# A transformer block on eight cores: the fourth query projection as a plain 32-bit product of unsplit operands

**Trace summary.** How to read it: one execution, slowest core, us unless ns; L and a number is a source line. 1 busy time by engine, 2 the same in 40 slices (tenths; PEclk the granted TensorE clock), 3 DMA queues, 4 the chain that set the end, 5 groups by cost and what they waited for, 6 DMA issues and landing times.

```text
span 240.5 us, 4302 instructions; the slowest of 8 cores (240.0 to 240.5 us)
## 1 busy us (share of the span) xinstructions
PE 231.0 (96%) x1537; PEld 209.8 (87%) x1537; DVE 186.7 (78%) x282; ACT 152.5 (63%) x329; POOL 124.0 (52%) x126
## 2 busy tenths in 40 slices
PE   7999899999999999999999999999989999999990
PEld 2899799998998988998989999888869989999980
DVE  1577998889989989878989877858576468588664
ACT  3477878786587496595775767556724346666442
POOL 0039988899589769965986849523300000000003
PEclk9999999999999999999999999999999999999999
DMA  6998475153455625546445500299951137970002
GB/s 159 302 272 266 131 182 175 40 176 90 133 176 146 202 53 170 174 106 201 107 158 172 174 4 4 79 270 303 272 178 19 74 121 241 226 223 4 1 0 87
DMA packets 12117, 35.30 MB, mean 147 GB/s; under 512 B 1472, under 2 KB 1856, under 8 KB 12096
## 3 DMA queue, kind: packets, MB, share of 16 engines
q1 hardware_dynamic: 11952, 34.90, 48.7%
q10 hardware_dynamic: 144, 0.13, 0.2%
HBM read 34.50 MB, written 0.52 MB: 146 GB/s over the span
## 4 chain that ended last, share of the span: by engine, by line
PE 76%; DVE 11%; issue 5%; ACT 4%; DMA 2%; POOL 1%; ACTq 0%; DVEq 0%; POOLq 0%
PE ps_proj L425 9%; PE ps_proj L426 9%; PE ps_proj L427 9%; PE ps_scores L524 6%; PE ps_outs L427 5%; PE ps_outs L426 5%; PE ps_outs L425 5%; PE ps_proj L511 4%; DVE w_lo L1002 4%; PE ps_pt L534 3%; PE ps_scores L425 2%; PE ps_scores L426 2%; PE ps_scores L427 2%; PE ps_o L426 2%; PE ps_o L425 2%
## 5 line engine op out<-in xcount | busy, mean ns | idle before, releaser
L1002 DVE TENSOR_TENSOR w_lo<-w_raw,w_hi 128x1024 fp32r<-128x1024 f32 (+1 forms) x52 | 74.5, 1443 | 8.9 <-ACT w_hi L763 8.7
L763 ACT ACTIVATE w_hi<-w_raw 128x1024 fp32r<-128x1024 f32 (+2 forms) x57 | 52.6, 943 | 4.6 <-DMA w_raw<-weights 4.1
L929 POOL TENSOR_TENSOR swapped<-swapped,cos_sin 128x512 f32<-128x512 f32 (+1 forms) x24 | 29.9, 1244 | 35.2 <-ACT swapped L784 35.2
L425 PE MATMUL ps_proj<-x_hi,w_hi 128*128 128x256 f32 (+1 forms) x128 | 38.5, 301 | 0.9 <-DVE w_lo L1002 0.9
L798 ACT ACTIVATE probs<-ps_scores,neg_max 128x128 f32<-128x128 f32 x64 | 22.6, 366 | 25.3 <-DVE neg_max L1071 25.2
L426 PE MATMUL ps_proj<-x_lo,w_hi 128*128 128x256 f32 (+1 forms) x128 | 36.9, 289 | 0.0
L427 PE MATMUL ps_proj<-x_hi,w_lo 128*128 128x256 f32 (+1 forms) x128 | 36.9, 288 | 0.0
L963 POOL TENSOR_TENSOR rstd<-var_eps,minus_half 128x1 f32<-128x1 f32 x3 | 1.7, 556 | 60.9 <-DVE var_eps L1109 60.9
L955 POOL TENSOR_SCALAR_AFFINE_SELECT masked<-pt_hi 128x512 fp32r<-128x512 f32 x32 | 26.4, 846 | 12.5 <-ACT pt_hi L805 12.5
L945 POOL TENSOR_TENSOR q_rot<-by_cos,swapped 128x512 f32<-128x512 f32 x16 | 31.5, 1971 | 2.4 <-DVE by_cos L1048 0.3
L425 PEld LDWEIGHTS ps_proj<-x_hi,w_hi 128*128 128x128 f32 x128 | 24.1, 188 | 1.1 <-DVE w_lo L1002 1.1
(11 more groups left out here) (202 smaller groups left out, 613.3 us busy)
## 6 DMA issues: line engine op xcount, KB each, us to landing
w_raw<-weights SPq DMA_DIRECT2D x41, 512.0 KB, 4.1
w_raw<-weights SPq DMA_DIRECT2D x12, 256.0 KB, 3.8
w_raw_more<-weights SPq DMA_DIRECT2D x5, 512.0 KB, 7.7
w_raw_more<-weights SPq DMA_DIRECT2D x7, 320.0 KB, 4.5
x_raw<-x_cols SPq DMA_DIRECT2D x4, 384.0 KB, 5.9
w_raw<-weights SPq DMA_DIRECT2D x4, 320.0 KB, 7.5
w_raw_more<-weights SPq DMA_DIRECT2D x3, 256.0 KB, 5.2
rows<-x_rows SPq DMA_DIRECT2D x1, 512.0 KB, 4.9
```

Of the source, the lines that this page charges most:

```text
L425: pe.matmul(out_, a[0], b[0], start=start, stop=False)
L763: act.activation(w_hi[:, split_slot(chunk), 0:wide], raw_of(chunk, slice(0, wide)), ACT.Copy).then_inc(w_hi_done, 1)
L929: pool.tensor_tensor(part, part, table, ALU.mult).then_inc(by_sin_done, 1)
L1002: dve.tensor_tensor(out_, full, hi, ALU.subtract).then_inc(done, 1)
```

**Old kernel.**

| what | value |
|---|---|
| device time, median of 3 runs | 243.93 us (243.29 to 244.39) |
| profiled execution, its own time | 242.27 us |
| its span on the slowest core | 240.5 us (cores 240.0 to 240.5) |
| PE busy | 231.0 us (96%) |
| DVE busy | 186.7 us (78%) |
| ACT busy | 152.5 us (63%) |
| POOL busy | 124.0 us (52%) |
| chain that ended last | PE 76%, DVE 11%, issue 5%, ACT 4%, DMA 2% |
| granted TensorE clock, mean of core 3 | 0.998 |

**Reference program.**

```python
q = (x @ wq).reshape(B, S, 32, 128)      # this projection is what the change touches
k = (x @ wk).reshape(B, S, 8, 128)
v = (x @ wv).reshape(B, S, 8, 128)
q, k = _rope(q, pos), _rope(k, pos)
scores = einsum('bqhgd,bshd->bhgqs', qg, k) * sm_scale    # then masked to the window
attn = softmax(scores)
x = layernorm(x + (attn @ v) @ wo)
h1, h3 = lora(x, w1, A1, B1), lora(x, w3, A3, B3)
x = layernorm(x + lora(silu(h1) * h3, w2, A2, B2))
```

**Change tried.** The chunk ("q", 3) is no longer split. It is taken out of the plan of splits on ScalarE and VectorE, and its place in the split counters is skipped (`split_no`, `plain_no`). TensorE multiplies it as eight plain 32-bit products of 128 x 128 by 128 x 256, straight from the raw weights and the raw tokens, once the chunk has landed. The load that next uses its raw slot waits for this projection to be done, where it waited for the split.

```diff
--- before.py
+++ after.py
@@ -126,8 +126,10 @@
 STACKED = [c for c in CHUNKS if c[0] in ("lora_b", "lora_b2")]
 
 
+FIRST_CHUNKS = {-1: LEAD + 3}
 SPLIT_LIMITS = {-1: 6, 0: 2, 1: 2, 2: 2, 7: 2, UNITS - 1: 1}
-AFTER_FILL = [0, 1, 0, 1, 1, 1, 0]
+AFTER_FILL = [0, 1, 0, 1, 1, 0, 0]
+WHOLE_FILL = ("q", LEAD)
 
 
 def last_up(n):
@@ -143,10 +145,10 @@
     plan, c = {}, 0
     for u in range(-1, UNITS):
         plan[u] = []
-        while c < len(CHUNKS) and len(plan[u]) < SPLIT_LIMITS.get(u, 3):
+        while c < len(CHUNKS) and len(plan[u]) < SPLIT_LIMITS.get(u, 3) and c < FIRST_CHUNKS.get(u, len(CHUNKS)):
             if c >= SPLIT_SLOTS and last_use.get(CHUNKS[c - SPLIT_SLOTS], UNITS) >= u:
                 break
-            plan[u].append(CHUNKS[c])
+            plan[u] += [CHUNKS[c]] if CHUNKS[c] != WHOLE_FILL else []
             c += 1
     steps, by_step, step = ffn_steps(), {i: [] for i in range(HT)}, 0
     for chunk in CHUNKS[c:]:
@@ -328,9 +330,13 @@
             r = RAW_AT[CHUNK_NO[chunk]]
             return w_raw[:, r, cols] if r < RAW_SLOTS else w_raw_more[:, r - RAW_SLOTS, cols]
 
+        def split_no(chunk):
+
+            return len([c for c in CHUNKS[:CHUNK_NO[chunk]] if c != WHOLE_FILL])
+
         def plain_no(chunk):
 
-            return len([c for c in CHUNKS[:CHUNK_NO[chunk]] if c not in STACKED])
+            return len([c for c in CHUNKS[:CHUNK_NO[chunk]] if c not in STACKED and c != WHOLE_FILL])
 
         def stacked_no(chunk):
             return STACKED.index(chunk)
@@ -390,6 +396,8 @@
                 if before is None:
                     if c >= FIRST_FFN:
                         sp.wait_ge(scores_done, SCORES_BEFORE[RAW_AT[c]])
+                elif before == WHOLE_FILL:
+                    sp.wait_ge(fill_done, FILL_NO[WHOLE_FILL] + 1)
                 elif before in STACKED:
                     sp.wait_ge(stack_split, stacked_no(before) + 1)
                 else:
@@ -484,7 +492,7 @@
                 kind, f, chunk = fill[0], FILL_NO[fill], fill[:2]
                 ps = fill_bank(f)
                 if f < len(fills_of(-1)):
-                    pe.wait_ge(w_hi_done, CHUNK_NO[chunk] + 1)
+                    pe.wait_ge(w_hi_done, split_no(chunk) + 1)
                 else:
                     pe.wait_ge(w_split, plain_no(chunk) + 1)
                 wait_bank(f)
@@ -509,6 +517,17 @@
                             pe.wait_ge(w_split, plain_no(chunk) + 1)
                         for k, (a, b) in enumerate(operands):
                             mm = pe.matmul(ps[:, cols], a[a_part], b[b_part], start=(n, k) == (0, 0), stop=(n, k) == (2, KD - 1))
+                mm.then_inc(fill_done, 1)
+
+            def project_whole(fill):
+
+                f, c = FILL_NO[fill], CHUNK_NO[fill]
+                pe.wait_ge(w_loaded[RAW_AT[c]], 16 * RAW_USE[c])
+                wait_bank(f)
+                for h in range(2):
+                    for k in range(KD):
+                        mm = pe.matmul(fill_bank(f)[:, h * OWN:(h + 1) * OWN], raw_of(fill, slice((h * KD + k) * HEAD, (h * KD + k + 1) * HEAD)),
+                                       x_raw[:, k, WINDOW:SEEN], start=k == 0, stop=k == KD - 1)
                 mm.then_inc(fill_done, 1)
 
             def score(u):
@@ -704,7 +723,9 @@
                     turn_probs(u - 1)
                 score(u)
                 for fill in fills_of(u):
-                    if fill[0] != "v":
+                    if fill == WHOLE_FILL:
+                        project_whole(fill)
+                    elif fill[0] != "v":
                         project(fill)
                 for o in outs_of(u):
                     output([o], range(BLOCKS)).then_inc(out_done, 1)
@@ -1008,7 +1029,7 @@
             def split_w(chunk):
 
                 c, s = CHUNK_NO[chunk], split_slot(chunk)
-                dve.wait_ge(w_hi_done, c + 1)
+                dve.wait_ge(w_hi_done, split_no(chunk) + 1)
                 if chunk in STACKED:
                     second = slice(SECTION, 2 * SECTION)
                     cols = slice(0, WIDTH[chunk[0]])
```

**Outcome.** About level: a run takes 0.33% less time than it did.

The changed kernel takes 242.69 us (median of 14 runs, 241.63 to 243.28), the kernel before in the same sitting 243.53 us (14 runs, 242.78 to 244.39). The ratio is 0.9967, 95% interval 0.9954 to 0.9979: about 0.8 us faster. Executions in which the cores of one die or both were granted a lower clock, and which took 262 to 266 us, are left out of every time given here.

A forecast was written before the change was run, and what follows sets the result against it. The prediction took TensorE to bound this stretch, back to back except for two short idle spells behind VectorE. An earlier value projection saves about 0.5 us: 243.9 - 0.5 = 243.4 us, range 242.5 to 244.4.

The forecast's parts named there:

- The idle 0.90 us in front of the product: TensorE after unit 0's scores: its 0.90 us wait for the fourth query chunk's low half would be gone.
- The price of the plain product: Fourth query chunk on TensorE: 16 records at 0.218 us for 256 columns, about 3.5 us, priced from the scores.
- What the product costs more than the split form: Fourth query chunk on TensorE: about 3.5 us plain against about 3.1 us before.
- VectorE's cosine product moves up, and the value chunk's low half with it: On VectorE: cosine product at 25.92, not 26.77; value chunk's low half starts about 0.8 us earlier, there at about 29.3.
- where the value projection starts: On TensorE behind the plain product: start near 29.6 in place of 30.16, about 0.55 us saved.
- It stays saved to the end, and the later reload does no harm: Later work hangs on TensorE, so the saving stays; raw-buffer reload waits some 3 us later, data wanted tens of microseconds on.
- The slower rival, 0.30 us a record: Plain product nearer 0.30 us a record (4.8 us) and late reload disturbing loads: 245.3 us; chance of slower 0.07.
- The rival of a larger gain: VectorE's whole 1.9 us would count all the way: about 242.1 us; chance of faster 0.15.

**Why the prediction was right, and where a term was off.**

The forecast was 243.4 us in a range of 242.5 to 244.4, with most of the chance on a change within 0.5%. Measured were 242.69 us and a ratio of 0.9967 (0.9954 to 0.9979). The direction and the main mechanism held: a wait of TensorE goes, and the value chunk's low half comes earlier. The saving was put at 0.5 us and came out at 0.8 us. The time itself lies 0.7 us below the forecast, near the lower end of the range: 0.4 us of that is the starting point, 243.9 us from three runs where fourteen gave 243.5, and 0.3 us is the saving.

The main cause: TensorE's work at the start of the first attention unit is paced by VectorE, which makes the low half of the fourth query chunk and then, behind a cosine product and the row maxima, the low half of the value chunk. The change takes the first of the two away. Counted from the start of that unit's scores on core 3, the value chunk's low half ends at 4.54 us in place of 5.44, and the value projection starts at 4.59 us in place of 5.48. The plain product, which takes more of TensorE's time than the three split ones, fits into what were waits. From those scores to the transposes behind the value projection it takes 7.53 us in place of 8.42, and the rest of the span is unchanged (207.46 against 207.40 us).

- **The idle 0.90 us in front of the product goes.** Right. The product starts 26.91 - 24.68 = 2.23 us after the scores' start before, and 25.87 - 24.71 = 1.16 us after. That is 1.07 us, more than the 0.90 us of the idle mark, since records overlap when TensorE doesn't wait.
- **The price of the plain product, 0.218 us a record, 3.5 us for the chunk.** Right. Its sixteen records start at 25.87 to 29.11 us, 3.24 us for fifteen steps: 0.216 us a record, 3.46 us for the chunk. The Trainium skill (FP8 and Floating Point Precision, TensorE Precision Notes) says that true FP32 takes four passes through the array. The trace comes near it: a plain product of 256 columns is two records, 0.43 us, and that is 3.7 times the 0.117 us from start to start of the split form's products of the same shape.
- **What the product costs more than the split form.** It was put at 0.4 us (3.5 against 3.1), with the old form measured to the end of its last record. From start to start the old form takes 24 x 0.117 = 2.8 us, and four plain chunks in stretches where TensorE has no wait made the kernel 2.5 us slower, 0.67 us each in the trace. It had no bearing on the outcome: with only the low half left out and three products kept, the kernel took 0.9972 (0.9956 to 0.9988) of the time before, and the 0.6 us of cheaper products were waited away (0.64 us of idle time).
- **VectorE's cosine product moves up, and the value chunk's low half with it.** Right, and indispensable. The low half starts 27.89 - 24.71 = 3.18 us after the scores' start, where it started 28.90 - 24.68 = 4.22 us after it. With the plain product alone and the splits kept, the kernel took 1.0005 (0.9988 to 1.0022) of the time before, with 0.71 us of waiting for that low half. So the earlier product is worth nothing without VectorE's relief, while the relief alone, by the run with three products, gives nearly the whole gain. The prediction's sum doesn't tell the two apart. It also took ScalarE's copy for the cosine product at its old time, 25.92 - 24.68 = 1.24 us after the scores' start, though the change takes ScalarE's high half from in front of it; the cosine product started at 1.04 us.
- **The step that was mis-sized: where the value projection starts.** It was put near 29.6 us, 4.9 us after the scores' start, as the end of the plain product, with the low half there at about 29.3 and ahead of TensorE by 0.3 us. The product's last record does end about there (25.87 + 3.62 = 29.49), but the next product needn't wait for that end. In the stretches without a wait it started 3.26 us after the plain chunk's first record, which here would be 1.16 + 3.26 = 4.42 us after the scores' start (an estimate). The low half ended at 4.54 and the projection started at 4.59, on core 3, and its first weight load waited 0.22 us for that low half. So VectorE and not the product's end set the start, and the saving up to it is 5.48 - 4.59 = 0.89 us in place of 0.55. The low half itself was forecast within 0.1 us (29.3 - 24.68 = 4.62 against 4.54).
- **It stays saved to the end, and the later reload does no harm.** Right: the queue waits 5.7 us for the projection, and on the same core ScalarE, the first reader of the loaded chunks, waits for no load between 26 and 100 us.
- **The slower rival, 0.30 us a record.** It didn't come: 0.216 us. The rival of a larger gain, VectorE's 1.9 us counting in full, didn't either: the value chunk's low half came 0.90 us earlier, since the cosine product in front of it then waits 1.17 us for ScalarE's copy.

**What to carry to other kernels.**

A plain 32-bit product that takes the place of three split ones costs TensorE more (0.67 us for a projection of 128 x 512 here), so it pays only where TensorE would stand waiting for the split, and only if the next thing in line is ready by then. Follow the producer past the first wait: when it also makes what the next product needs, ending the first wait alone gains nothing, and relieving the producer gains both. Then look at the rows of the weight loads too: here the matmul rows showed no wait any more, while the weight load in front of the value projection still waited for VectorE, so a cheaper product would have gained nothing. For a gain of this size, measure on one core from the start of one pipelined record to the start of another, not from an end to a start, and check that the rest of the span is the same.

**What was not expected of the hardware.**

The lead-in differs between cores and executions by more than the whole gain: the scores of unit 0 started between 24.46 and 26.00 us on the eight cores of the changed kernel, and between 24.01 and 24.68 us before. The same stretch behind it repeats to 0.03 us on all eight. The change isn't needed for a late start: with the low half alone left out, one core started its scores at 26.02 us. What makes the lead-in later was not examined; on core 7 of the changed kernel the chain of waits begins with a load of tokens of 4.07 us.

The value chunk's low half takes 1.22 us on all eight cores of the kernel before. In the changed kernel it takes 1.31 to 1.38 us on the six cores where it starts 3.17 to 3.23 us after the scores, and 1.22 us on the two where it starts at 3.35 and 3.36; it ends within 0.05 us of the same place on all of them. The cause stays open.
